# Routing dealt out over the units of two blocks, and the expert weights' split at one per unit over two blocks

### Which function is being tuned?

```python
xf = layernorm(x)
shared = silu(xf @ shared_w1.T) * (xf @ shared_w2.T) @ shared_w3.T          # hidden width 1024
scores = sigmoid(xf @ router_w.T)                                           # 8 experts
_, top_idx = top_k(scores + expert_bias, 2)
gates = scores * one_hot(top_idx, 8).sum(axis=-2)
h1, h2 = split(einsum('td,ehd->teh', xf, w12))                              # 256 each
routed = einsum('teh,edh->td', silu(h1) * h2 * gates[:, :, None], w3)
x = x + layernorm(shared + routed)
```

### Which lines change?

The exponential of the logits moves to the start of ScalarE's work in the phase, and score, bias and the first search for the best expert to the start of VectorE's. The rest of the routing moves to earlier units: the choice of two experts to units 1 to 3 of block 0, the ranks' matmuls to unit 4 of block 0, the sums to its units 5 to 7, placement to unit 0 of block 1, and the destinations and gates to units 1 to 4 of block 1. The ranks are copied out of PSUM at once. The tiles' names move from block 2 to unit 6 of block 1. The 16 expert weights are split one per unit over blocks 2 and 3, and the DMA queue's order follows. One more block is peeled from the loop.

```diff
@@ -1168,7 +1168,7 @@
         step_done = sem("step_done")
         chosen_ready = sem("chosen_ready")
         rank_ready = sem("rank_ready")
-        placed = sem("placed")
+        ranks_kept = sem("ranks_kept")
         routed = sem("routed")
         rows_loaded = [sem("rows_loaded0"), sem("rows_loaded1")]
         dest_copied = [sem("dest_copied0"), sem("dest_copied1")]
@@ -1186,9 +1186,9 @@
 
             if isinstance(j, int) and j == 0 and m < len(shared_w) - 2:
                 return (m + 2,)
-            if isinstance(j, int) and j == 2:
-                n = len(expert_w) // units
-                return expert_numbers[m * n:(m + 1) * n]
+            if isinstance(j, int) and j in (2, 3):
+                n = (j - 2) * units + m
+                return expert_numbers[n:n + 1]
             return ()
 
         block = ctx.enter_context(nc.Block())
@@ -1211,10 +1211,12 @@
                 if isinstance(j, int) and j == 1:
                     load_w(sp, expert_numbers[:2])
                 if isinstance(j, int) and j == 2:
-                    load_w(sp, expert_numbers[2:])
+                    load_w(sp, expert_numbers[2:units + 2])
+                if isinstance(j, int) and j == 3:
+                    load_w(sp, expert_numbers[units + 2:])
                 shared.store(sp, j)
 
-            peeled(sp, half, work, heads=3)
+            peeled(sp, half, work, heads=4)
             shared.all_stored(sp)
             for q in range(2):
                 sp.wait_ge(rows_sent[q], half * 16 * NT * TOP_K)
@@ -1274,25 +1276,24 @@
                     if first_ and m % (units // halves) == 0:
 
                         pe.wait_ge(w_low, m // (units // halves) * 3 + 3)
-                    if isinstance(j, int) and j == 1 and m == 1:
+                    if first_ and m == 4:
                         ranks()
-                    if isinstance(j, int) and j == 1 and m == units - 2:
-
-                        pe.wait_ge(placed, 1)
+                    if first_ and m == units - 2:
+
+                        pe.wait_ge(ranks_kept, 2)
 
                 shared.tensor(pe, j, last, before_up, before_down)
 
             shared.turn(pe, 0)
-            peeled(pe, half, work, heads=3)
+            peeled(pe, half, work, heads=4)
 
         @block.scalar
         def _(act):
+            act.activation(prob, logits[:], ACT.Exp, scale=-1.0).then_inc(exp_done, 1)
             split_high(act, range(2))
             shared.split_x_high(act, 0)
-
-            act.activation(prob, logits[:], ACT.Exp, scale=-1.0).then_inc(exp_done, 1)
             peeled(act, half, lambda j, first_, last: shared.scalar(
-                act, j, last, lambda m: split_high(act, to_split(j, m))), heads=3)
+                act, j, last, lambda m: split_high(act, to_split(j, m))), heads=4)
 
         @block.vector
         def _(dve):
@@ -1324,8 +1325,6 @@
                 step(dve.tensor_tensor(out, match, over_experts(best[:]), ALU.is_equal))
 
             def set_up():
-                dve.wait_ge(small_loaded, 64)
-                dve.tensor_copy(upper[:], mask_f[:])
                 dve.memset(ones[:], 1.0)
                 dve.memset(sums[0][:, 0:TOKEN_TILES, :], 0.0)
                 dve.memset(sums[1][:, 0:TOKEN_TILES, :], 0.0)
@@ -1337,7 +1336,21 @@
                 dve.wait_ge(exp_done, 1)
                 step(dve.tensor_scalar(prob, prob, 1.0, None, ALU.add))
                 step(dve.reciprocal(prob, prob))
+
+            def add_bias():
+                dve.wait_ge(small_loaded, 64)
+                dve.tensor_copy(upper[:], mask_f[:])
                 step(dve.tensor_tensor(value, prob, over_tiles(bias[:]), ALU.add))
+
+            def keep_ranks():
+
+                dve.wait_ge(rank_ready, 1)
+                dve.tensor_copy(sums[0][:, TOKEN_TILES:, :],
+                                total_ps[:].rearrange("p (t e) -> p t e", e=NE)).then_inc(ranks_kept, 1)
+                dve.wait_ge(ranks_kept, 1)
+                dve.tensor_tensor(value, rank_ps[:].rearrange("p (t e) -> p t e", e=NE), sums[0][:, TOKEN_TILES:, :],
+                                  ALU.subtract).then_inc(ranks_kept, 1)
+                dve.wait_ge(ranks_kept, 2)
 
             doublings = TOKEN_TILES.bit_length() - 1
             upto = sums[doublings % 2]
@@ -1347,9 +1360,6 @@
 
                 for n in stages:
                     src, dst, reach = sums[n % 2], sums[(n + 1) % 2], 1 << n
-                    if n == 0:
-                        dve.wait_ge(rank_ready, 1)
-                        step(dve.tensor_copy(src[:, TOKEN_TILES:, :], total_ps[:].rearrange("p (t e) -> p t e", e=NE)))
                     step(dve.tensor_tensor(dst[:, TOKEN_TILES:, :], src[:, TOKEN_TILES:, :],
                                            src[:, TOKEN_TILES - reach:2 * TOKEN_TILES - reach, :], ALU.add))
 
@@ -1368,17 +1378,17 @@
 
             def place():
 
-                step(dve.tensor_tensor(slot, upto[:, TOKEN_TILES:, :],
-                                       total_ps[:].rearrange("p (t e) -> p t e", e=NE), ALU.subtract))
-                step(dve.tensor_tensor(slot, slot, rank_ps[:].rearrange("p (t e) -> p t e", e=NE), ALU.add))
-                dve.tensor_tensor(slot, slot, over_tiles(base[:]), ALU.add).then_inc(placed, 1)
-                dve.wait_ge(placed, 1)
+                step(dve.tensor_tensor(slot, upto[:, TOKEN_TILES:, :], value, ALU.add))
+                step(dve.tensor_tensor(slot, slot, over_tiles(base[:]), ALU.add))
 
             def choose(k, one_hot):
 
                 step(dve.tensor_tensor(value, one_hot, slot, ALU.mult))
                 step(dve.tensor_reduce(picked[:], value, AX_X, ALU.add))
                 step(dve.tensor_copy(dest[:, :, k], picked[:]))
+
+            def weigh(k, one_hot):
+
                 step(dve.tensor_tensor(value, one_hot, prob, ALU.mult))
                 reduced = dve.tensor_reduce(gates[:, :, k], value, AX_X, ALU.add)
                 if k == 0:
@@ -1400,40 +1410,44 @@
                     split_low(dve, to_split(j, m))
                     if first_:
                         if m == 1:
-                            set_up()
-                        if m == 4:
-                            score()
-                        if m == 5:
-                            find_best()
-                        if m == 6:
                             take_best(first)
-                        if m == 7:
+                        if m == 2:
                             step(dve.scalar_tensor_tensor(value, first, TAKEN, value, ALU.mult, ALU.add))
                             find_best()
+                        if m == 3:
+                            take_best(second)
+                            dve.tensor_tensor(chosen[:], first, second, ALU.add).then_inc(chosen_ready, 1)
+                        if m == 5:
+                            keep_ranks()
+                            add_up(range(0, 1))
+                        if m == 6:
+                            add_up(range(1, 4))
+                        if m == 7:
+                            add_up(range(4, doublings))
                     if isinstance(j, int) and j == 1:
                         if m == 0:
-                            take_best(second)
-                            dve.tensor_tensor(chosen[:], first, second, ALU.add).then_inc(chosen_ready, 1)
+                            count()
+                            place()
+                        if m == 1:
+                            choose(0, first)
                         if m == 2:
-                            add_up(range(0, doublings // 2))
+                            weigh(0, first)
                         if m == 3:
-                            add_up(range(doublings // 2, doublings))
+                            choose(1, second)
                         if m == 4:
-                            count()
-                        if m == 5:
-                            place()
+                            weigh(1, second)
                         if m == 6:
-                            choose(0, first)
-                        if m == 7:
-                            choose(1, second)
-                    if isinstance(j, int) and j == 2 and m == 0:
-                        name_tiles()
+                            name_tiles()
 
                 shared.vector(dve, j, last, between)
 
+            score()
+            set_up()
             split_low(dve, range(2))
             shared.split_x_low(dve, 0)
-            peeled(dve, half, work, heads=3)
+            add_bias()
+            find_best()
+            peeled(dve, half, work, heads=4)
 
 
 def experts_phase(nc, xs, ys, w12_s, we3_s, ident, tile_expert):
```

### What did one profiled run look like?

One profiled execution on the slowest core, in us unless ns is written; L12 is line 12 of the kernel. 1 busy time (PEld: TensorE's weight loads), 2 busy tenths in 40 slices (PEclk: granted clock), 3 DMA queues, 4 the chain that ended last, 5 costly groups with the idle time before them and its releaser, 6 DMA issues. The chain is left out here.

```text
span 2420.3 us, 47033 instructions
## 1 busy us (share of the span) xinstructions
PE 2254.5 (93%) x13825; PEld 1932.0 (80%) x13827; DVE 1430.6 (59%) x3456; ACT 1442.8 (60%) x3613; POOL 946.6 (39%) x987
## 2 busy tenths in 40 slices
PE   5999999999999999999999758799899999899996
PEld 4888888888888888888888647588788888788885
DVE  5677677776677776777676447333344444366564
ACT  4777777777777777777777433333355555444443
POOL 3444444444444434444444100666300000166673
PEclk9999999999999999999999879799999999999998
DMA  4222332232233223223322122544233333346553
GB/s 124 71 71 65 87 87 69 61 87 66 68 82 87 69 69 87 62 68 82 87 68 67 57 89 89 189 142 145 92 94 104 104 102 104 124 118 145 145 144 71
DMA packets 180644, 226.44 MB, mean 94 GB/s; under 512 B 20081, under 2 KB 141426, under 8 KB 180594
## 3 DMA queue, kind: packets, MB, share of 16 engines
q1 hardware_dynamic: 157554, 175.45, 25.9%
q0 software_dynamic: 23040, 50.35, 8.0%
HBM read 89.93 MB, written 85.46 MB: 72 GB/s over the span
## 5 line engine op out<-in xcount | busy, mean ns | idle before, releaser
L884 POOL TENSOR_TENSOR kq<-roped,kq 128x512 fp32r<-128x512 f32 x192 | 247.5, 1289 | 386.0 <-ACT kq L504 386.0
L998 PE MATMUL sh_h_ps<-sh_xT,shared_w_split 128*128 128x512 f32 x1536 | 385.4, 403 | 6.3 <-DVE sh_xT L1056 6.0
L356 PE MATMUL s_ps<-kq 128*128 128x512 f32 (+3 forms) x1536 | 329.3, 338 | 28.8 <-POOL kq L884 28.8
L998 PEld LDWEIGHTS sh_h_ps<-sh_xT,shared_w_split 128*128 128x128 f32 x1536 | 289.5, 194 | 69.1 <-issue 6.7
L878 POOL TENSOR_TENSOR roped<-rope_c,wq_in 128x512 f32<-128x512 f32 x192 | 248.0, 1292 | 244.4 <-DMA wq_in<-rope_s 216.4
L511 ACT ACTIVATE probs<-s_ps,neg_max 128x512 f32<-128x512 f32 (+3 forms) x512 | 267.8, 532 | 86.4 <-DVE neg_max L678 83.9
L672 DVE TENSOR_TENSOR pT<-t_ps,pT 128x512 fp32r<-128x512 f32 (+3 forms) x512 | 231.0, 482 | 135.9 <-ACT pT L504 135.1
L382 PEld LDWEIGHTS o_ps<-pT,v_split 128*128 128x128 f32 x1536 | 247.3, 192 | 53.5 <-DVE pT L672 17.9
L356 PEld LDWEIGHTS s_ps<-kq 128*128 128x128 f32 x1536 | 239.7, 193 | 54.4 <-issue 37.4
L382 PE MATMUL o_ps<-pT,v_split 128*128 128x512 f32 (+3 forms) x1536 | 271.5, 326 | 4.5 <-DVE pT L672 2.6
L504 ACT ACTIVATE pT<-t_ps 128x512 fp32r<-128x512 f32 (+3 forms) x512 | 201.9, 435 | 109.4 <-PE t_ps L368 107.8
(11 more groups left out here) (157 smaller groups left out, 3809.1 us busy)
## 6 DMA issues: line engine op xcount, KB each, us to landing
wq_in<-rope_s SPq DMA_DIRECT2D x384, 128.0 KB, 2.3
expert_rows<-filler SPq DMA_DIRECT2D x136, 128.0 KB, 2.0
e_x<-expert_rows SPq DMA_DIRECT2D x136, 128.0 KB, 2.0
expert_results<-e_y SPq DMA_DIRECT2D x136, 128.0 KB, 1.7
x_in<-_attn_hidden_states_dram SPq DMA_DIRECT2D x16, 512.0 KB, 4.1
x_res<-_attn_hidden_states_dram SPq DMA_DIRECT2D x16, 512.0 KB, 5.6
out_dram<-yn SPq DMA_DIRECT2D x16, 512.0 KB, 3.5
xn<-wkv_in SPq DMA_DIRECT2D x16, 512.0 KB, 3.4
```

The lines of the kernel that those rows point to most:

```text
L356: pe.matmul(bank[:, c0:c0 + keys], kq[:, p % 2, 1 + h, a, i * P:(i + 1) * P], kq[:, p % 2, 0, c, 0:keys], start=(n == 0), stop=False)
L884: pool.tensor_tensor(kq[:, parity, j, LO, :], roped[:, r, :], kq[:, parity, j, HI, :].bitcast(F32), ALU.subtract).then_inc(kq_lo, 1)
L998: mm = pe.matmul(bank[:], w[:, a, k, m * P:(m + 1) * P], xT[:, c, k, :], start=(n == 0), stop=(n == 3 * KC - 1))
```

### How fast was the old version?

| what | before |
|---|---|
| median of 3 runs | 2416.0 us (2414.94 to 2417.67) |
| the profiled execution's own time; its span | 2421.92 us; 2420.3 us |
| busy in the span: PE / DVE / ACT / POOL | 2254.5 / 1430.6 / 1442.8 / 946.6 us |
| 1480 to 1500 us: PE busy, granted clock | 19.60 of 20.00 us, 1.00 |
| 1500 to 1520 us: PE busy, granted clock, DMA share | 14.98 of 20.00 us, 0.83, 0.67 |
| 1520 to 1540 us: PE busy, granted clock, DMA share | 12.07 of 20.00 us, 0.77, 0.62 |
| 1540 to 1560 us: PE busy, granted clock, DMA share | 14.71 of 20.00 us, 0.89, 0.52 |
| 1560 to 1580 us: PE busy, granted clock, DMA share | 16.44 of 20.00 us, 0.83, 0.63 |
| 1600 to 1650 us: PE busy, granted clock, DMA share | 49.67 of 50.00 us, 1.00, 0.49 |
| ACT's waits for expert weights to land, in the routing phase | 34.7 us in 13 waits, the longest 6.6 us |

### What did the forecast say?

The prediction took TensorE to bound the routing phase, except in block 2, where it starves. Its terms: 2416 - 33 (excess of blocks 2 and 3) + 3 (excess kept) + 1 (routing cost), 2387 us, range 2380 to 2395 us.

### Faster or slower?

The edit saved 1.3% of the run time.

The changed kernel takes 2386.38 us (median of 4 runs, 2385.12 to 2387.53), the kernel before 2415.64 us in the same comparison (2414.94 to 2417.67): a ratio of 0.9873, with a 95% interval of 0.9861 to 0.9886, or 29 us less. The profiled execution has a span of 2385.9 us. That is 34.4 us under the span of before; the profiled execution of before, at 2421.92 us, was itself 5.9 us over its median, so the medians give the size of the gain and the traces its place.

A forecast was written before the change was run, and what follows sets the result against it.

The forecast's parts named there:

- block 2 starves on pairs of weights: Routing phase, block 2: TensorE waits on two weight splits per unit; 32 us too long, 33 us in all with block 3.
- block 2 would keep 3 us of it: Block 2 after the change: perhaps 3 us of its excess stays, none in block 3; about 30 us given back.
- A buffer's turn: Expert-weight buffers: landing plus 4.8 us, so 9.9 or 8.1 us; 5.0 and 4.1 us a unit against TensorE's 4.2 us.
- single loads land sooner than pairs: Expert-weight loads, one per unit: should land sooner than pairs, which took 5.1 us for 512 KB and 3.3 us for 256 KB.
- the routing's new places cost 1 us: Blocks 0 and 1: units 1 to 3 and unit 0 respectively get crowded by moved routing work, costing 1 us.
- nearly pays for itself: Routing moved forward: long waits at the score and in later units go, against crowded early units; 1 us cost.
- the sends don't end the phase: Phase end: GpSimd's last send moves to about 1706 us, TensorE's last matmuls to about 1715 us, still later.
- contention could hold units of both blocks at over 6.3 us: Blocks 2 and 3: loads compete with GpSimd's rows, excess only spread over 16 units; about 2422 us, slower given 0.02.

### Why was the prediction right, and where a step was off?

The main cause: in block 2 of the kernel before, two expert weights were landed and split in each of 8 units on a stage of two buffers, so landing and splitting took turns and TensorE starved; block 2 took 67.9 us. One weight per unit over two blocks lets a load land while the other buffer is split, and block 2 took 35.3 us. One turn in the kernel before, from its timelines of VectorE and ScalarE in order of time:

```profile
1515.52 2.35 DVE L1119 TENSOR_TENSOR w_split<-stage,w_split 128x1024 fp32r<-128x1024 f32 x2
1520.34 1.06 ACT L1113 ACTIVATE w_split<-stage 128x1024 fp32r<-128x1024 f32 x1 [4.08 <-DMA stage<-in_L_ffn_w_dram]
1522.99 1.06 ACT L1113 ACTIVATE w_split<-stage 128x1024 fp32r<-128x1024 f32 x1 [1.58 <-DMA stage<-in_L_ffn_w_dram]
1525.22 2.35 DVE L1119 TENSOR_TENSOR w_split<-stage,w_split 128x1024 fp32r<-128x1024 f32 x2
```

From the end of one pair's low halves to the end of the next pair's 9.7 us passed (1517.87 to 1527.57 us), 5.1 us of it until the second weight of the pair had landed. With four buffers and still two weights per unit block 2 took 39.9 us. With two buffers, pairs, and no rows sent beside the loads it took 61.1 us, so GpSimd's work beside the loads accounts for some 6.7 us, in one trace. The clock was not the cause either: in block 2 of the kernel before TensorE was busy 46.2 us at a granted clock of 0.82, 11 us longer than after the change, but with the routing alone moved it was busy only 41.8 us, at 0.90, and the block was just as long (68.1 us). The Trainium skill's page "Trainium Kernel Development and Optimization" (section Best Practices) advises to double-buffer, so that DMA and compute overlap. The runs here agree where the two buffers are filled and emptied in turn (35.3 us); filled and emptied as a pair they overlapped next to nothing (67.9 us).

But splitting one weight per unit over two blocks, with the routing left where it was, took the kernel only to 2398.5 us, 18 of the 29 to 31 us (by which of its two medians the kernel before is taken, 2415.6 or 2417.0 us). In that kernel TensorE ended at 1709.3 us, and the experts' first fetch waited until 1728.6 us for rows that GpSimd was still sending at 1721.5 us. With the routing moved forward as well that send came at 1704.7 us, and the blocks' output at 1712.1 us came last again. The earlier routing by itself cost time (2419.5 us, ratio 1.0015), as the sends were not last while block 2 was long. So the two parts aren't a sum: 18 us less and 2 us more apart, 29 us less together. With the weights alone, the last send's record ends at 1722.51 us and the fetch that waits for the rows begins 6.1 us later. The Trainium skill's page "Perfetto Trace Analysis" (section "DMA Instruction — SWDGE (GPSIMD)") says that such a record ends when the descriptors are written, not when the data has moved. The trace agrees: the 6.1 us hold the change of phase too, but in the changed kernel the landing of the blocks' output and that change took 3.3 us together (1712.08 to 1715.42 us), so at least 2.8 us are left between the record's end and the rows. By the same 6.1 us the changed kernel's sends, whose last record ends at 1705.82 us, would have let the fetch begin at about 1712 us, an estimate: they stay some 3.5 us off the end of the phase.

The forecast was 2387 us, between 2380 and 2395 us; the measured time is 2386.4 us, so the range held and the main mechanism with it. Two steps were off. Point by point:

- That block 2 starves on pairs of weights, at 33 us over an undisturbed block of about 36 us: the mechanism was right. An undisturbed block takes 35.1 us (1640.06 - 1604.91 us in the trace of before), so the excess of blocks 2 and 3 was 34.1 us.
- That block 2 would keep 3 us of it: mis-sized. It kept 0.2 us. A buffer's turn was estimated at 5.1 us of landing and 4.8 us of the rest, 9.9 us. In the changed kernel one ran from 1505.17 us (low half done) over 1509.92 us (the next weight landed) to 1513.37 us: 4.75 us up to the landing, issue among it, and 3.45 us of the rest, 8.2 us for two units. A slower one took 8.9 us, and TensorE, a unit ahead, hardly felt it: the down matmuls of successive units follow each other every 4.2 to 4.4 us. That single loads land sooner than pairs held, at 4.7 against 5.1 us for 512 KB.
- That the routing's new places cost 1 us: right in size for blocks 0 and 1, which became 0.8 and 0.1 us longer, though 0.5 us of it isn't a wait on the routing: block 0's first 24 matmuls took 8.47 instead of 7.99 us. A wait in unit 0 of block 1 grew from 1.42 to 1.93 us, and crowded units of block 0 got waits of 0.48 and 0.78 us, while the wait of 1.85 us at the score went.
- That the routing "nearly pays for itself" and the sends don't end the phase: the second half held, with the last send at 1704.7 us (1706 forecast) and TensorE's last matmuls at 1709.2 us (1715 forecast). The first half is the step that missed what the move is worth. It weighed the moved work's waits on VectorE, and did not ask where the sends would stand without the move: they would have ended the phase and taken 12 us of the gain (2398.5 against 2386.4 us). As the forecast was for both parts together, the sum was not hurt.
- That contention could hold units of both blocks at over 6.3 us: it didn't happen; the DMA share rose to 0.83 and the units stayed at 4.2 to 4.4 us.

That the number came within 1 us is in part luck. The terms forecast 29 us, and the medians differ by 29.3 us; but the two traces, from which the terms above are measured, differ by 34.4 us: 32.7 us in the routing phase, 1.2 us before it and 0.5 us behind it. The profiled execution of before was 5.9 us over its median, and that of after 1.15 us. Part of this lies ahead of the phase: the router's matmuls at the end of attention, which no change touches, begin at 1405.84 us in the trace of before and between 1399.38 and 1405.13 us in the five others. How much of the 32.7 us is this one execution's stays open.

### What carries over to other kernels?

Two buffers overlapped loading and using here only when they were filled and emptied in turn; when each step takes both, count one full landing plus one full use per step, and spread the pieces out or add buffers. When a slow stretch on one engine is removed, look for the stream that was hidden behind it (here GpSimd's sends, 20 us before the end) and ask by how much it now comes last. Parts of a change that cost or give little alone can be worth much more together, so test each alone before dropping it.

### What was not expected of the hardware?

The landing time of a load isn't told by the sends beside it alone. Loaded in pairs, 512 KB landed in 5.1 us beside GpSimd's sends and in 3.7 us without them, at a DMA share of 0.62 to 0.67 against 0.32 to 0.49 between 1500 and 1540 us. Loaded one per unit beside the sends, the same size landed in 3.6 us where the routing had stayed in place (share 0.65 to 0.75) and in 4.7 us in the changed kernel (0.60 to 0.83). What makes this last difference stays open.

In block 2 of the kernel without sends beside the loads TensorE's granted clock was 0.83 between 1520 and 1540 us, where TensorE waited for splits again and again, up to 4.43 us at a time. 12 down matmuls took 2.93 us there, for the most part at 1.2 GHz, as against 1.58 us at the full 2.4 GHz; with one weight per unit the clock stayed at 1.00.
